# One tile of eight scaled and rounded by ScalarE in the FFN's first stage

## The chip, the cores and the metric

The kernel runs on one core of one Trainium2 chip. The metric is the device time of one execution, in microseconds (us). Engines are named as the profile names them: PE is TensorE, PEld its weight loads, DVE is VectorE, ACT is ScalarE, POOL is GpSimd, SP is the engine that issues most transfers.

## The reference: what is computed

A residual graph layer over 10,000 nodes of 1,024 features is followed by a residual quantised feed-forward network (FFN). Only the first half of the FFN matters here. Cut to it:

```python
def _quant_act_int8(x):                       # QMAX = 127, QMIN = -128
    amax = jnp.maximum(jnp.quantile(jnp.abs(x), 1.0 - 0.005), EPS)
    s = QMAX / amax
    q = jnp.clip(jnp.round(x * s), QMIN, QMAX) / s
...
h = _layernorm(x, ln_g, ln_b)
h = _qlinear(h, w1)                           # int8 activations times ternary weights, 1024 to 64
h = jax.nn.gelu(h, approximate=False)
out = _qlinear(h, w2)                         # the quantile of gelu's output is needed first
```

Each row of h is scaled by s, rounded to a whole number, bounded to -128..127, multiplied with a ternary 64 x 1024 matrix and sent through gelu.

## The kernel before, in words

The 10,000 rows are cut into 79 tiles of 128 rows (the last has 16), numbered 0 to 78. The kernel is a sequence of stages, each a block that all engines enter and leave together. The graph layer takes most of the time. Then a search on DVE finds the quantile amax. Then comes the stage that this case is about, which I call the h stage; its tiles and semaphores begin with `h_`. After it, a second search (during which SP loads forty tiles of x) and the output stage follow.

In the h stage every tile t passes through these steps:

- SP loads it from memory into one of eight slots of `h2_buf` (named `h_in` in the profile), slot t mod 8, as soon as tile t-8 has left that slot (L1380).
- DVE's first pass, `rounded` (L1478): in place, times kap[0] (which is 127 / amax), plus MAGIC = 1.5 * 2^23. Adding that constant in fp32 rounds to a whole number.
- DVE's second pass, `bounded` (L1485): minus MAGIC, minimum with 127, written as bf16 to `qs` (`h_q`), one of four slots. It waits until PE has turned tile t-4.
- PE, `turn` (L1409): eight 128x128 transposes into PSUM (`h_pT`).
- ACT's copy (L1451): relu(x + 128) from PSUM to `qt` (`h_qT`), 128x1024 bf16.
- PE, `hidden` (L1418, L1420): nine matmuls into half of `h_pu`; the first takes the 128 out again.
- For each pair of tiles ACT computes gelu (L1442) into G and its absolute value (L1445) into `h_abs`; DVE keeps the largest 8 of each half row (`largest`, L1494 and L1495); POOL copies these into `cand2` (L1399).

Each engine executes its own list in order. On DVE the step of tile t is: first pass of t+1, second pass of t and, if t is odd, `largest` for the pair (t-5, t-4). On ACT the step of tile t is: copy of t and, if t is odd, gelu and absolute value of the pair (t-3, t-2). On PE it is: turn(t+2), hidden(t). `tiles_over` runs tiles 0 to 7 written out, then a loop of eight turns of eight tiles (8 to 71), then tiles 72 to 78 written out. The engines are tied only by counting semaphores: s_r (first pass done), s_q (second pass done), s_T (turned), s_qt (copied), s_u (multiplied), s_G, s_A, s_top, s_c.

Of the kernel before, what the change touches and what calls it, by code (L numbers as in the profile page):

```python
# [24 lines left out]
ACT = mybir.ActivationFunctionType  # L25
# [3 lines left out]
P = 128  # L29
N, D, H, E = 10000, 1024, 64, 12500  # L30
DC = D // P
TILES = -(-N // P)
# [11 lines left out]
MAGIC = 1.5 * 2.0 ** 23  # L44
# [37 lines left out]
def after(eng, sem, n):  # L82

    if not isinstance(n, int) or n > 0:
        eng.wait_ge(sem, n)
# [34 lines left out]
def build(nc, x_in, src_in, dst_in, w_in, b_in, lng_in, lnb_in, w1_in, w2_in, out):  # L120
# [9 lines left out]
    def sb(ctx, name, shape, dt=F32):  # L130
        return ctx.enter_context(nc.sbuf_tensor(name, shape, dt))

    def ps(ctx, name, shape, dt=F32):
        return ctx.enter_context(nc.psum_tensor(name, shape, dt))

    def sem(ctx, name):
        return ctx.enter_context(nc.semaphore(name))
# [20 lines left out]
    kap = sb(top, "kap", [P, 8])  # L158
# [1025 lines left out]
    h2_buf = sb(first, "h_in", [P, 8, D])  # L1184
    h2_in = [sem(first, f"h_loaded{i}") for i in range(8)]
# [148 lines left out]
    with ExitStack() as top2:  # L1334
        with ExitStack() as c:
# [6 lines left out]
            w1sumf = sb(c, "h_w1sumf", [P, H])  # L1342
            neg = sb(c, "h_neg", [P, P], BF16)
            pos = sb(c, "h_pos", [P, 1])
            pT = [ps(c, f"h_pT{i}", [P, D], BF16) for i in range(4)]
            pu = [ps(c, f"h_pu{i}", [P, 512]) for i in range(2)]
            s_id, s_kap, s_r, s_q, s_T, s_qt, s_u, s_G, s_A, s_top, s_c, s_dve = (sem(c, "h_" + n) for n in (
# [3 lines left out]
            with nc.Block() as block:  # L1351
# [14 lines left out]
                def place(t):  # L1366

                    return t.c % 8, t.i + t.c // 8 if t.m == 8 else t.c // 8
# [15 lines left out]
                @block.gpsimd  # L1384
                def _(pool):
                    nc.gpsimd.memset(identb[:, :], 0.0).then_inc(s_id, 1)
                    nc.gpsimd.memset(cand2[:, :], 0.0).then_inc(s_id, 1)
                    nc.gpsimd.memset(G[:, GC - P:GC], 0.0).then_inc(s_id, 1)
                    nc.gpsimd.memset(neg[:, :], -128.0).then_inc(s_id, 1)
                    nc.gpsimd.memset(pos[:, :], 128.0).then_inc(s_id, 1)  # L1390
                    pool.wait_ge(s_id, 5)
                    nc.gpsimd.affine_select(out=identb[:, :], in_=identb[:, :], compare_op=ALU.not_equal, fill=1.0, base=0,
                                            pattern=[[-1, P]], channel_multiplier=1).then_inc(s_id, 1)

                    def keep(t):

                        rows, n = (H, 8) if t.last else (P, 16)
                        wait_alone(pool, s_top, t.half + 1)
                        nc.gpsimd.tensor_copy(cand2[0:rows, bass.ds(t.half * 16, n)], top16[0:rows, t.po, 0:n]).then_inc(s_c, 1)  # L1399

                    tiles_over(pool, lambda t: keep(t) if t.odd or t.last else None)

                @block.tensor
                def _(pe):
                    def turn(t):
                        pe.wait_ge(s_q, t.t + 1)
                        after(pe, s_qt, t.t - 3)
                        for d in range(DC):
                            last = nc.tensor.matmul(pT[t.slot][:, d * P:(d + 1) * P], qs[:, t.slot, d * P:(d + 1) * P],  # L1409
                                                    identb[:, :], start=True, stop=True, is_transpose=True)  # L1410
                        last.then_inc(s_T, 1)

                    def hidden(t):

                        pe.wait_ge(s_qt, t.t + 1)
                        after(pe, s_G, t.half - 1)
                        rows = slice(t.odd * H, (t.odd + 1) * H)
                        nc.tensor.matmul(pu[t.po][rows, 0:P], w1sum[:, :], neg[:, :], start=True, stop=False)  # L1418
                        for d in range(DC):
                            last = nc.tensor.matmul(pu[t.po][rows, 0:P], w1T[:, d, :], qt[:, t.slot, d * P:(d + 1) * P],  # L1420
                                                    start=False, stop=(d == DC - 1))
                        last.then_inc(s_u, 1)

                    def both(t):
                        if t.plus(2).within(0, TILES):
                            turn(t.plus(2))
                        hidden(t)

                    pe.wait_ge(s_id, 6)
                    pe.wait_ge(s_kap, 1)  # L1430
                    turn(Tile(0, 0))
                    turn(Tile(0, 1))
                    tiles_over(pe, both)

                @block.scalar
                def _(act):
                    def gelu(t):

                        rows, n = (H, TAIL) if t.last else (P, P)
                        wait_alone(act, s_u, 2 * t.half + (1 if t.last else 2))  # L1440
                        g = G[0:rows, bass.ds(t.half * P, n)]
                        nc.scalar.activation(g, pu[t.po][0:rows, 0:n], ACT.Gelu, scale=kap[0:rows, 1:2]).then_inc(s_G, 1)  # L1442
                        after(act, s_top, t.half - 1)
                        wait_alone(act, s_G, t.half + 1)
                        nc.scalar.activation(ga[0:rows, t.po, 0:n], g, ACT.Abs).then_inc(s_A, 1)  # L1445

                    def step(t):
                        act.wait_ge(s_T, t.t + 1)
                        after(act, s_u, t.t - 3)

                        nc.scalar.activation(qt[:, t.slot, :], pT[t.slot][:, :], ACT.Relu, bias=pos[:, 0:1]).then_inc(s_qt, 1)  # L1451
                        if t.odd and t.plus(-2).within(0, TILES):
                            gelu(t.plus(-2))

                    act.wait_ge(s_id, 6)
                    act.wait_ge(s_kap, 1)
                    tiles_over(act, step)
                    gelu(Tile(0, 77))
                    gelu(Tile(0, 78))

                @block.vector
                def _(dve):
                    v = nc.vector
                    st = Steps(dve, s_dve)

                    st.link(v.tensor_scalar(kap[:, 2:3], amax[:, 0:1], EPS_Q, None, ALU.max))
                    st.link(v.reciprocal(kap[:, 3:4], kap[:, 2:3]))
                    st.link(v.tensor_scalar(kap[:, 0:1], kap[:, 3:4], QMAX, None, ALU.mult))
                    st.link(v.reciprocal(kap[:, 3:4], kap[:, 0:1]))
                    st.link(v.tensor_tensor(kap[:, 1:2], kap[:, 3:4], gam[:, 0:1], ALU.mult))  # L1470
                    st.link(v.tensor_reduce(w1sumf[:, :], w1T[:, :, :].rearrange("p k h -> p h k"), AX, ALU.add))
                    v.tensor_copy(w1sum[:, :], w1sumf[:, :]).then_inc(s_kap, 1)
                    dve.wait_ge(s_id, 6)

                    def rounded(t):
                        s, turn = place(t)
                        dve.wait_ge(h2_in[s], 16 * turn + 16)
                        v.tensor_scalar(h2_buf[:, s, :], h2_buf[:, s, :], kap[:, 0:1], MAGIC, ALU.mult, ALU.add)\  # L1478
                            .then_inc(s_r, 1)

                    def bounded(t):

                        dve.wait_ge(s_r, t.t + 1)
                        after(dve, s_T, t.t - 3)
                        v.tensor_scalar(qs[:, t.slot, :], h2_buf[:, place(t)[0], :], -MAGIC, QMAX, ALU.add, ALU.min).then_inc(s_q, 1)  # L1485

                    def largest(t):

                        after(dve, s_c, t.half - 1)
                        wait_alone(dve, s_A, t.half + 1)  # L1490
                        if t.last:
                            v.max(top16[0:H, t.po, 0:8], ga[0:H, t.po, 0:TAIL]).then_inc(s_top, 1)
                        else:
                            v.max(top16[:, t.po, 0:8], ga[:, t.po, 0:HALF])  # L1494
                            v.max(top16[:, t.po, 8:16], ga[:, t.po, HALF:P]).then_inc(s_top, 1)  # L1495

                    def step(t):
                        if t.plus(1).within(0, TILES):
                            rounded(t.plus(1))
                        bounded(t)  # L1500
                        if t.odd and t.plus(-4).within(0, TILES):
                            largest(t.plus(-4))

                    rounded(Tile(0, 0))
                    tiles_over(dve, step)
                    for k in (75, 77, 78):
                        largest(Tile(0, k))
# [248 lines left out]
```

## Time and profile before

| | us |
|---|---|
| median of 3 runs | 1450.02 (1449.73 to 1452.18) |
| profiled execution, its own time | 1456.81 |
| span of that execution, first to last instruction | 1455.1 |
| h stage, from DVE's first pass of tile 0 to its last instruction | 1125.5 to 1243.4 |
| DVE busy over the span | 85% |
| ACT busy over the span | 51% |
| PE busy over the span | 79% |

The profiled execution is 6.8 us above the median of the runs. Durations and starts are read from that one execution. The shares over the whole span are averages over stages with different limits; they say nothing of the h stage, which has to be read by itself.

### The profile page before, as it was taken

The page shows a single profiled execution, that of the slowest core. Times are in us where ns is not written, and L with a number is a line of the kernel's source. Part 1 is how long each engine was busy: PE and PEld are TensorE (multiplying, and loading weights), DVE is VectorE, ACT ScalarE, POOL GpSimd, SP SyncE. Part 2 cuts the span into 40 slices and gives each one's busy share as a digit, 9 for nine tenths or more (in the row PEclk, how much of TensorE's full clock was granted, in tenths as well). Part 3 has the DMA queues.
Part 4 walks back from the last instruction along what each step waited for, and adds up shares of the span by engine and source line. Part 5 has one row for each costly group of instructions (what it writes and reads, how often), then busy time and mean ns, then how long its engine had stood idle before and what let it go on. Part 6 is the DMA issues. An engine that isn't in the chain of part 4 may idle for free. (4 is left out here: it accounts for less than half of the span.)

```text
span 1455.1 us, 24852 instructions
## 1 busy us (share of the span) xinstructions
PE 1148.3 (79%) x7475; PEld 631.7 (43%) x7475; DVE 1234.8 (85%) x2598; ACT 737.3 (51%) x969; POOL 619.6 (43%) x387
## 2 busy tenths in 40 slices
PE   1659999999999999999999999999900888213232
PEld 1535554555555555555555555555500666100000
DVE  8656799988999899988998889888657999778887
ACT  7335475656566666665666566656410899100000
POOL 1126555565656565656565656565520233000000
PEclk9779999999999999999999999999955899655555
DMA  4134344444444444444444444443230898789999
GB/s 162 31 105 144 129 147 131 152 162 145 163 154 158 145 159 144 159 144 159 144 159 144 159 144 159 144 159 117 87 129 6 319 379 314 308 332 403 404 415 391
DMA packets 77577, 273.14 MB, mean 188 GB/s; under 512 B 11068, under 2 KB 11076, under 8 KB 77540
## 3 DMA queue, kind: packets, MB, share of 16 engines
q1 hardware_dynamic: 59236, 210.74, 40.8%
q10 hardware_dynamic: 11264, 40.97, 6.9%
q0 software_dynamic: 7040, 21.00, 4.7%
q8 instruction: 17, 0.28, 0.1%
q14 instruction: 20, 0.16, 0.0%
HBM read 149.74 MB, written 122.92 MB: 187 GB/s over the span
## 5 line engine op out<-in xcount | busy, mean ns | idle before, releaser
L868 PE MATMUL prod<-Whi,yhi 128*128 128x512 f16 x1264 | 376.6, 380 | 0.7 <-DVE ylo L957 0.7
L868 PE MATMUL prod<-Wlo,yhi 128*128 128x512 f16 x1264 | 376.5, 380 | 0.0
L868 PE MATMUL prod<-Whi,ylo 128*128 128x512 f16 x1264 | 376.3, 380 | 0.0
L746 POOL TENSOR_TENSOR hs<-hs,lng 128x1024 f32<-128x1024 f32 x79 | 188.9, 2391 | 102.5 <-ACT hs L798 101.6
L739 POOL TENSOR_TENSOR zglo<-zg,zghi 128x1024 f16<-128x1024 f32 x40 | 85.3, 2132 | 279.0 <-ACT zghi L773 249.2
L748 POOL TENSOR_TENSOR hs<-hs,lnb 128x1024 f32<-128x1024 f32 x79 | 188.8, 2390 | 6.2
L868 PEld LDWEIGHTS prod<-Wlo,yhi 128*128 128x128 f16 x1264 | 123.6, 98 | 149.6 <-issue 0.6
L868 PEld LDWEIGHTS prod<-Whi,ylo 128*128 128x128 f16 x1264 | 123.6, 98 | 149.6 <-issue 0.6
L868 PEld LDWEIGHTS prod<-Whi,yhi 128*128 128x128 f16 x1264 | 120.4, 98 | 131.6 <-issue 1.1
L852 PE MATMUL zT<-ident,z 128*128 128x128 f32 x632 | 148.6, 280 | 20.2 <-POOL zglo L739 17.2
L921 DVE SCALAR_TENSOR_TENSOR mask<-vs,brk 128x1024 f32<-128x1024 f32 (+1 forms) x75 | 150.8, 2011 | 1.9 <-ACT vs L807 1.9
L853 PE MATMUL zT<-hit,zghi 128*128 128x128 f16 x632 | 139.5, 221 | 0.0
L854 PE MATMUL zT<-hit,zglo 128*128 128x128 f16 x632 | 139.4, 221 | 0.0
L943 DVE SCALAR_TENSOR_TENSOR x<-prod,dout,xs 128x1024 f32<-128x1024 f32 x79 | 101.1, 1279 | 35.5 <-PE prod L868 31.4
L798 ACT ACTIVATE hs<-x,cf_e 128x1024 f32<-128x1024 f32 x79 | 98.1, 1242 | 65.3 <-DVE cf_e L963 65.3
L1694 PE MATMUL o_po<-w2T,o_q 64*128 64x512 bf16 x158 | 45.0, 614 | 104.4 <-DVE o_q L1720 104.4
L789 ACT ACTIVATE yhi<-zT 128x1024 f16<-128x1024 f32 x79 | 80.2, 1016 | 83.1 <-PE zT L854 83.0
L763 ACT ACTIVATE z<-xs,cf_x 128x1024 f32<-128x1024 f32 x79 | 97.9, 1239 | 44.6 <-DVE cf_x L915 44.2
L1451 ACT ACTIVATE h_qT<-h_pT,h_pos 128x1024 bf16<-128x1024 bf16 x79 | 85.9, 1106 | 61.7 <-PE h_pT L1409 60.0
L923 DVE MAX8 top<-mask 128x8 f32<-128x1024 f32 (+1 forms) x79 | 97.0, 1228 | 7.1
L852 PEld LDWEIGHTS zT<-ident,z 128*128 128x128 f32 x632 | 89.4, 141 | 29.8 <-issue 20.9
L957 DVE TENSOR_TENSOR ylo<-zT,yhi 128x1024 f16<-128x1024 f32 x79 | 94.6, 1198 | 8.2 <-ACT yhi L789 8.1
(269 smaller groups left out, 1887.8 us busy)
## 6 DMA issues: line engine op xcount, KB each, us to landing
xs<-in_x SPq DMA_DIRECT2D x78, 512.0 KB, 4.5
x_rows<-x SPq DMA_DIRECT2D x78, 512.0 KB, 2.9
h_rows<-hs SPq DMA_DIRECT2D x78, 512.0 KB, 4.5
h_in<-h_rows SPq DMA_DIRECT2D x78, 512.0 KB, 5.3
x_resident<-x_rows SPq DMA_DIRECT2D x40, 512.0 KB, 14.9
out_rows<-x_resident ACTq DMA_DIRECT2D x40, 512.0 KB, 5.7
o_x<-x_rows SPq DMA_DIRECT2D x38, 512.0 KB, 6.6
out_rows<-o_x ACTq DMA_DIRECT2D x38, 512.0 KB, 6.7
```

The lines of the kernel that those rows point to most:

```text
L746: nc.gpsimd.tensor_tensor(hs[:, b.slot, :], hs[:, b.slot, :], lng[:, :], ALU.mult).then_inc(S["h1_ready"], 1)
L748: nc.gpsimd.tensor_tensor(hs[:, b.slot, :], hs[:, b.slot, :], lnb[:, :], ALU.add).then_inc(S["h2_ready"], 1)
L763: nc.scalar.activation(z32[:, t.odd, :], xs[:, t.slot, :], ACT.Identity, bias=cf["x"][:, t.slot, 1:2], scale=cf["x"][:, t.slot, 0:1]).then ...
L798: nc.scalar.activation(hs[:, b.slot, :], x1[:, b.odd, :], ACT.Identity, bias=cf["e"][:, b.slot, 1:2], scale=cf["e"][:, b.slot, 0:1]).then_ ...
L852: nc.tensor.matmul(o, z32[:, t.odd, dd], ident[:, :], start=True, stop=False, is_transpose=True)
L853: nc.tensor.matmul(o, zghi[:, t.po, dd], sel, start=False, stop=False)
L854: last = nc.tensor.matmul(o, zglo[:, t.po, dd], sel, start=False, stop=True)
L868: last = nc.tensor.matmul(prod[t.odd][:, hh], y[:, t.odd, dd], W[:, d, hh], start=(d == 0 and y is yhi and W is Whi), stop=(d == DC - 1 an ...
L921: st.link(v.scalar_tensor_tensor(out=mask[0:rows, :], in0=v_in[0:rows, :], scalar=brk[0:rows, 1:2], in1=v_in[0:rows, :], op0=ALU.is_le, op ...
L923: st.link(v.max(top8[0:rows, t.slot, :], mask[0:rows, :]))
L943: v.scalar_tensor_tensor(out=x1[:, b.odd, :], in0=prod[b.odd][:, :], scalar=dout[:, bass.ds(b.t, 1)], in1=xs[:, b.slot, :], op0=ALU.mult, ...
L957: v.tensor_tensor(ylo[:, t.odd, :], zT[t.odd][:, :], yhi[:, t.odd, :], ALU.subtract)\
```

## The change

In every group of eight tiles, the one with t mod 8 = 4 (tiles 4, 12, ..., 76: ten of the 79) gets its first pass from ACT in place of DVE. ACT does it in place, as Identity with scale kap[0] and bias MAGIC (a new 128x1 tile, `magic`, which POOL fills at the start of the stage), right after its copy of the tile two before (t mod 8 = 2). A new semaphore s_ra tells DVE that it is done. DVE's second pass of such a tile waits for s_ra; for the others the number that it waits for on s_r is counted anew, as s_r now counts seven tiles of eight.

```diff
@@ gpsimd
+                    nc.gpsimd.memset(magic[:, :], MAGIC).then_inc(s_id, 1)
-                    pool.wait_ge(s_id, 5)
+                    pool.wait_ge(s_id, 6)
@@ scalar
                         if t.odd and t.plus(-2).within(0, TILES):
                             gelu(t.plus(-2))
+                        if t.c % 8 == 2:
+                            rounded_by_act(t.plus(2))
+
+                    def rounded_by_act(t):
+                        s, turn = place(t)
+                        act.wait_ge(h2_in[s], 16 * turn + 16)
+                        nc.scalar.activation(h2_buf[:, s, :], h2_buf[:, s, :], ACT.Identity, bias=magic[:, 0:1],
+                                             scale=kap[:, 0:1]).then_inc(s_ra, 1)
@@ vector
+                    def by_act(t):
+                        return t.c % 8 == 4
 ...
                     def bounded(t):
-                        dve.wait_ge(s_r, t.t + 1)
+                        _, turn = place(t)
+                        if by_act(t):
+                            dve.wait_ge(s_ra, turn + 1)
+                        else:
+                            dve.wait_ge(s_r, 7 * turn + t.c % 8 + (1 if t.c % 8 < 4 else 0))
                         after(dve, s_T, t.t - 3)
 ...
                     def step(t):
-                        if t.plus(1).within(0, TILES):
+                        if t.plus(1).within(0, TILES) and not by_act(t.plus(1)):
                             rounded(t.plus(1))
                         bounded(t)
```

The first place is ACT's list inside the loop, from its copy of the tile with t mod 8 = 1 to that of the tile with t mod 8 = 3. Line numbers of the changed kernel are higher; `h_qT` is the copy, G and `h_abs` are gelu and absolute value. Before:

```order
L1451 ACTIVATE h_qT<-h_pT1,h_pos 128x1024
L90 ISA
L1442 ISA
L1442 ACTIVATE G<-h_pu1,kap 128x128
L85 REGISTER_ALU
L1445 ACTIVATE h_abs<-G 128x128
L1448 REGISTER_ALU
L85 REGISTER_ALU
L1451 ACTIVATE h_qT<-h_pT2,h_pos 128x1024
L1448 REGISTER_ALU
L1451 ACTIVATE h_qT<-h_pT3,h_pos 128x1024
```

And in the changed kernel, from the absolute value on:

```order
L1448 ACTIVATE h_abs<-G 128x128
L1451 REGISTER_ALU
L85 REGISTER_ALU
L1454 ACTIVATE h_qT<-h_pT2,h_pos 128x1024
L1462 ISA
L1463 ACTIVATE h_in<-h_in,h_magic,kap 128x1024
L1451 REGISTER_ALU
L1454 ACTIVATE h_qT<-h_pT3,h_pos 128x1024
```

A third 128x1024 instruction now stands between two copies that were neighbours.

The second place is DVE's list inside the loop, from `largest` in the step t mod 8 = 1 to `largest` in the step t mod 8 = 3. Before:

```order
L1495 MAX h_top<-h_abs 128x8
L1478 TENSOR_SCALAR h_in<-h_in,kap 128x1024
L1483 REGISTER_ALU
L85 REGISTER_ALU
L1485 TENSOR_SCALAR h_q<-h_in 128x1024
L1478 TENSOR_SCALAR h_in<-h_in,kap 128x1024
L1483 REGISTER_ALU
L1485 TENSOR_SCALAR h_q<-h_in 128x1024
L85 REGISTER_ALU
L1494 MAX h_top<-h_abs 128x8
```

And in the changed kernel, going on to the second pass of the tile with t mod 8 = 4:

```order
L1513 MAX h_top<-h_abs 128x8
L1492 TENSOR_SCALAR h_in<-h_in,kap 128x1024
L1501 REGISTER_ALU
L85 REGISTER_ALU
L1503 TENSOR_SCALAR h_q<-h_in 128x1024
L1501 REGISTER_ALU
L1503 TENSOR_SCALAR h_q<-h_in 128x1024
L85 REGISTER_ALU
L1512 MAX h_top<-h_abs 128x8
L1513 MAX h_top<-h_abs 128x8
L1492 TENSOR_SCALAR h_in<-h_in,kap 128x1024
L1499 REGISTER_ALU
```

Between the second passes of the tiles 2 and 3 of the eight, one first pass is gone; the rest of DVE's list is the same.

## Rows read from the trace of the kernel before

**Rows 1.** First line of the page.

```profile
span 1455.1 us, 24852 instructions
```

**Rows 2.** Busy time by windows, a middle stretch of the h stage.

```profile
core 0: us, PE busy (x) PEld busy (x) DVE busy (x) ACT busy (x) POOL busy (x), PEclk, DMA share, GB/s
1185.00:1205.00 20.00, 17.64 (x246) 14.03 (x244) 20.00 (x44) 19.01 (x29) 6.71 (x8) 1.00 0.98 363
```

**Rows 3.** Groups of instructions, 1185.74 to 1230.54: busy, mean ns | idle before.

```profile
L1451 ACT ACTIVATE h_qT<-h_pT,h_pos 128x1024 bf16<-128x1024 bf16 x33 | 35.8, 1106 | 0.8 <-issue 0.7
L1478 DVE TENSOR_SCALAR h_in<-h_in,kap 128x1024 f32<-128x1024 f32 x33 | 24.4, 739 | 0.0
L1485 DVE TENSOR_SCALAR h_q<-h_in 128x1024 bf16<-128x1024 f32 x33 | 22.5, 682 | 0.0
```

**Rows 4.** Timeline of DVE (start, us, line): tiles 36, 37, 41, 44.

```profile
1180.11 0.68 DVE L1485 TENSOR_SCALAR h_q<-h_in 128x1024 bf16<-128x1024 f32 x1
1180.71 0.74 DVE L1478 TENSOR_SCALAR h_in<-h_in,kap 128x1024 f32<-128x1024 f32 x1
...
1181.37 0.68 DVE L1485 TENSOR_SCALAR h_q<-h_in 128x1024 bf16<-128x1024 f32 x1
...
1187.01 0.68 DVE L1485 TENSOR_SCALAR h_q<-h_in 128x1024 bf16<-128x1024 f32 x1
...
1191.31 0.68 DVE L1485 TENSOR_SCALAR h_q<-h_in 128x1024 bf16<-128x1024 f32 x1
```

**Rows 5.** Timeline of ACT: copies of 36 and 37; gelu; copies of 42 and 43.

```profile
1181.67 2.21 ACT L1451 ACTIVATE h_qT<-h_pT,h_pos 128x1024 bf16<-128x1024 bf16 x2
...
1189.51 0.37 ACT L1442 ACTIVATE G<-h_pu,kap 128x128 f32 x1
...
1189.96 0.31 ACT L1445 ACTIVATE h_abs<-G 128x128 f32 x1
...
1190.18 2.12 ACT L1451 ACTIVATE h_qT<-h_pT,h_pos 128x1024 bf16<-128x1024 bf16 x2
```

**Rows 6.** Timeline of PE: turn of tile 36.

```profile
1180.84 0.62 PE L1409 MATMUL h_pT<-h_ident,h_q 128*128 128x128 bf16 x8 [0.28 <-DVE h_q L1485]
```

**Rows 7.** Line L763, graph layer: ns min/median/max, first and last start.

```profile
L763 ACT ACTIVATE z<-xs,cf_x x79: 1229/1241/1248, 80.7 to 1025.4; 128x1024 f32<-128x1024 f32 x79
```

**Rows 8.** Timeline at the stage's end: DVE released by ACT.

```profile
1240.26 0.31 ACT L1445 ACTIVATE h_abs<-G 128x128 f32<-128x128 f32 x1
...
1240.67 0.23 DVE L1494 MAX8 h_top<-h_abs 128x8 f32<-128x64 f32 x1 [1.74 <-ACT h_abs L1445]
```

**Rows 9.** Timeline at the stage's start: copies 0 to 2, copy 3, first largest.

```profile
1128.76 3.49 ACT L1451 ACTIVATE h_qT<-h_pT,h_pos 128x1024 bf16<-128x1024 bf16 x3 [58.38 <-PE h_pT L1409]
...
1133.08 1.11 ACT L1451 ACTIVATE h_qT<-h_pT,h_pos 128x1024 bf16<-128x1024 bf16 x1 [0.82 <-PE h_pT L1409]
...
1136.24 0.23 DVE L1494 MAX8 h_top<-h_abs 128x8 f32<-128x64 f32 x1 [2.44 <-ACT h_abs L1445]
```

**Rows 10.** Windows of 2 us, columns as in rows 2.

```profile
1136.00:1138.00 2.00, 0.09 (x3) 0.10 (x3) 1.76 (x5) 2.00 (x3) 0.64 (x1) 1.00 0.99 401
1138.00:1140.00 2.00, 1.98 (x27) 1.54 (x28) 2.00 (x6) 1.89 (x5) 0.56 (x1) 0.90 0.60 207
1140.00:1142.00 2.00, 2.00 (x19) 1.63 (x18) 2.00 (x5) 1.68 (x3) 0.69 (x1) 0.50 0.94 299
```

**Rows 11.** Timeline: two turns on PE, then largest on DVE.

```profile
1137.91 0.62 PE L1409 MATMUL h_pT<-h_ident,h_q 128*128 128x128 bf16 x8 [1.91 <-DVE h_q L1485]
...
1140.89 1.03 PE L1409 MATMUL h_pT<-h_ident,h_q 128*128 128x128 bf16 x8
...
1145.55 0.23 DVE L1494 MAX8 h_top<-h_abs 128x8 f32<-128x64 f32 x1 [0.81 <-issue]
```

**Rows 12.** DMA issues in 1143 to 1228 us: count, KB, us to landing.

```profile
h_in<-h_rows SPq DMA_DIRECT2D x60, 512.0 KB, 5.3
```

**Rows 13.** Timeline: POOL's last constant at the stage's start.

```profile
1124.55 0.29 POOL L1392 TENSOR_SCALAR_AFFINE_SELECT h_ident<-h_ident 128x128 bf16<-128x128 bf16 x1 [0.15 <-POOL h_pos L1390]
```

**Rows 14.** Timeline: the next stage's first transfers.

```profile
1243.74 6.29 SPq L1530 DMA_DIRECT2D x_resident<-x_rows  x11
```

More of the change, by code:

```diff
@@ L1344, in build @@
             pos = sb(c, "h_pos", [P, 1])
+            magic = sb(c, "h_magic", [P, 1])
+            s_ra = sem(c, "h_rounded_by_act")
             pT = [ps(c, f"h_pT{i}", [P, D], BF16) for i in range(4)]
@@ L1427, in both @@
                         hidden(t)
-                    pe.wait_ge(s_id, 6)
+                    pe.wait_ge(s_id, 7)
                     pe.wait_ge(s_kap, 1)
@@ L1453, in step @@
                             gelu(t.plus(-2))
-                    act.wait_ge(s_id, 6)
+                        if t.c % 8 == 2:
[5 more added lines that the diff above has]
+                                             scale=kap[:, 0:1]).then_inc(s_ra, 1)
+                    act.wait_ge(s_id, 7)
                     act.wait_ge(s_kap, 1)
@@ L1472, in _ @@
                     v.tensor_copy(w1sum[:, :], w1sumf[:, :]).then_inc(s_kap, 1)
-                    dve.wait_ge(s_id, 6)
+                    dve.wait_ge(s_id, 7)
+                    def by_act(t):
+                        return t.c % 8 == 4
                     def rounded(t):
```

## The prediction

> **What bounds the kernel now.** The change touches the h stage alone, about 118 us of a span of 1455.1 us [rows 1], so I read that stage and not the page's shares. First the windows: in 20 us of its middle DVE is busy for all 20.00 us, ACT for 19.01 and PE for 17.64 at full granted clock [rows 2]. DVE sets the pace and ACT is only 5% behind it; the page's 51% for ACT over the span hides this. The groups show the same from the other side: neither of DVE's two passes has any idle time before it, at 739 and 682 ns each, and ACT's 33 copies wait for 0.8 us together [rows 3]. DMA moves 363 GB/s there [rows 2], but a load lands 5.3 us after its issue [rows 12], while its slot is free for about 8.5 us before the first pass wants it (seven tiles of 1.40 us, less one of each pass). Transfers don't hold anybody.
>
> Then the timeline, for the length of one turn of eight tiles. Tile numbers come from counting DVE's second passes in it. That of tile 36 starts at 1180.11 and that of tile 44 at 1191.31 [rows 4]: 11.20 us per eight tiles. Instructions of one engine overlap a little, so what counts is start to start: from 1180.11 to 1180.71 a second pass takes 0.60, from 1180.71 to 1181.37 a first pass 0.66 [rows 4]. An ACT copy takes 1.01: two of them, the second 1.11 long, end 2.12 after the first starts [rows 5]. Gelu to absolute value is 0.45 and absolute value to the next copy 0.22, 0.67 for a pair of tiles [rows 5]. So ACT's own work in a turn of eight is 4 x (2.02 + 0.67) = 10.76 us of the 11.20. It has 0.44 us to spare per turn.
>
> **What the change does, part by part.**
>
> Removed: ten first passes on DVE, 0.66 us each. On DVE alone a turn would go from 11.20 to 10.54.
>
> Added on ACT: ten 128x1024 fp32 activations, SBUF to SBUF, each with a scale and a bias read from a column. The h stage has none. The nearest row is L763 of the graph layer, Identity with the same shapes, types and two column operands: 1241 ns [rows 7]. The stage's own copy, 1106 ns [rows 3], has bf16 data from PSUM and one column operand; it is the lower bound, and 1248 ns, L763's longest, the upper one. I take 1.24, since L763 is the same instruction in every respect, and 1.14 of it from start to start, as the copies overlap by 0.10.
>
> On that choice between 1.11 and 1.24 the Trainium skill, page "ScalarE: Activation LUTs", section "What ACT_TABLE_LOAD costs", has a rule: each column operand of an activation adds about 93 ns to 186 ns plus 0.833 ns per element. By it the new instruction would take 1225 ns, and the sum below would be 0.15 us smaller over the ten; L763's row agrees within 16 ns.
>
> First bound, ACT by itself: 10.76 + 1.14 = 11.90 us per turn against 11.20. ACT becomes busier than DVE ever was, 0.70 us per turn more. Ten rounded tiles have nine turns between them (4 to 12, ..., 68 to 76), so 6.3 us.
>
> Second, the new wait. ACT rounds tile t+2 only after its copy of t, and that copy depends on DVE's second pass of t, so a loop DVE - PE - ACT - DVE closes. Followed from the second pass of one ACT tile (36) to that of the next (44), with the times of before for what stays in order:
>
> - second pass of 36 to second pass of 41, DVE alone with nothing removed: 1187.01 - 1180.11 = 6.90 [rows 4];
> - second pass of 41 over PE's turn, copy of 41, gelu and absolute value to the copy of 42: 1190.18 - 1187.01 = 3.17 [rows 4, 5];
> - the copy of 42 until ACT's next instruction: 1.01;
> - the rounding of 44 by ACT: 1.24;
> - hand-over to DVE. An ACT instruction that ends at 1240.26 + 0.31 = 1240.57 releases DVE at 1240.67, 0.10 [rows 8]; DVE to PE it is 0.05 (1180.11 + 0.68 to 1180.84) [rows 4, 6]. I take 0.08.
>
> The sum is 12.40 us, 1.20 more than 11.20, and longer than ACT's own 11.90, so this loop sets the pace. During it DVE stands before the second pass of 44 with all of its later work queued behind: the second passes that PE waits for, and the semaphore on which SP issues loads. The 0.66 that DVE saves falls exactly in this stall and buys nothing: it arrives 0.66 earlier at a gate that opens later.
>
> After the gate, does ACT keep up, so that the 3.17 stays as measured? Counted from the start of the rounding: ACT's copies of 43 and (after gelu) 44 start at 1.14 and 2.82. DVE starts second pass 44 at 1.32, and its copy can start 1.40 later: second pass 37 at 1181.37 to copy 37 at 1181.67 + 2.21 - 1.11 = 1182.77 [rows 4, 5]. That is 2.72, so ACT is the later one by 0.10; two odd tiles further DVE is (its 1.40 pitch is longer than ACT's 1.345), well before the next rounding. The 3.17 may be off by 0.1.
>
> The first tile, 4, is apart. Copies 0 to 2 end at 1132.25 [rows 9]; the rounding starts at 1132.15, so copy 3 starts at 1133.29 instead of 1133.08. DVE waits at 1136.24 for the first absolute value anyway, 2.44 us long [rows 9], and both second passes that the rounding delayed fit into that wait. Cost: 0.2 us.
>
> POOL's extra memset delays the identity matrix, done at 1124.84 [rows 13]. The first that needs POOL's constants is DVE's first pass of tile 0, at 1125.5 (the stage's first instant in the table), 0.66 us later. The added memset is of one column, and POOL's last constant, a whole matrix, took 0.29; bounded by that, the addition is hidden. The semaphore arithmetic is of the sequencer's kind and runs ahead of DVE; I cost it at nothing, and since DVE stands at the gate in each turn, a few hundredths there would vanish too. The extra wait of ACT for its load costs nothing: the load was due earlier for DVE.
>
> **The sum:** 9 x 1.20 + 0.2 = 11.0 us. Nothing later takes it back: the next stage, whose first transfers start at 1243.74 [rows 14], is entered by all engines together. The profiled execution would go from 1456.81 to 1467.8. It lies 6.8 us above the median of the runs, so a run would take 1450.0 + 11.0 = 1461.0 us.
>
> **The rivals.**
>
> *Only ACT's own work counts.* If the loop is looser than I add it up (a copy that starts earlier because PE turns earlier), the floor is ACT's list: 9 x 0.70 + 0.2 = 6.5, 1456.5 us. For it: the 3.17 contains an ACT that was itself nearly full. Against: every link was measured end to end.
>
> *PE's clock falls.* While DVE stands at the gate PE has nothing to turn: its next turn comes at about 1.56 + 1.01 + 1.24 + 0.08 + 0.73 = 4.62 us after the second pass of tile t (t mod 8 = 2), and its earlier work (two turns and two groups of nine matmuls, back to back, at 0.62 each from 0.73 on [rows 6]) is done after 3.2 us: an estimated gap of 1.4 us in each turn of eight. In the trace the regular gaps of 0.28 us leave the clock alone, while after the one gap of 1.91 us [rows 11] the granted clock fell from 1.00 to 0.50, 2.4 to 1.2 GHz [rows 10]. A turn then took 1.03 in place of 0.62 us, and DVE lost 0.81 us right after [rows 11]. 1.4 lies between 0.28 and 1.91, nearer to the latter, but PE is dense on both sides of it. With a fall in each turn the cost per turn would be 0.4 (the slower turn on the loop) to 1.2 (both): 4 to 11 us more, about 1468. A fall in some turns is likelier than in all. The Trainium skill, page "TensorE: Matmul & The Clock Gate", section "A second HAM failure mode: psum-queue depth-cycling", tells of a kernel whose clock went up and down because PE idled briefly between groups of matmuls; by that rule the time would be this rival's, and the trace has just one such fall to speak for it. Conversely, the fall that the trace has could vanish, as PE's gap near tile 6 becomes shorter: 0.8 us less.
>
> *ACT has room, and the kernel gets faster.* DVE had been the bound, and without ten first passes the stage would end 6.6 us sooner: 1443.4 us. It decides at the price of the ACT instruction: it would have to fit in the 0.44 us that ACT has to spare, and even then the loop would need it near zero. Every ACT instruction of 128x1024 in the trace takes 1.1 us or more [rows 3, 7]. Only a reading error of mine on who waits would bring it about. No change within 0.2% (2.9 us, about what a measurement can tell) would need a price of some 0.4 us on the loop.
>
> **How the numbers follow.** The loop as added up, 1457.5 to 1464: 0.63. ACT's own work alone, 1455 to 1457.5: 0.13. Clock falls in several turns, 1464 to 1472: 0.14. No change: 0.05. Faster: 0.05. The likeliest gives 1461.0. The range of 8 in 10 is 1455.5 to 1467: it leaves out the signs other than slower (0.10) and the worst of the clock. Slower by over 0.2% has 0.90.
>
> **What the changed profile would show.** ACT busy near 20 of 20 us only if the floor holds; by my loop it is 11.90 / 12.40, 96%. The rounding near 1.24 us, ten of them. DVE idle before L1503, released by ACT, some 1.7 us in each of nine turns (12.40 - 10.54 = 1.86), about 17 us in all, and next to none elsewhere. Second passes of ACT tiles 12.4 us apart. PE's granted clock at 1.00 in the middle, with gaps of 1.4 us. Wrong would be: turns of 11.9 (the floor), PE turns of 1.03 us in the middle (the clock), or a rounding shorter than 1.1 us.

## The result and the profile after

The changed kernel takes 1462.45 us (median of 4 runs, 1462.02 to 1463.85) against 1450.8 us for the kernel before on the same chip (1449.73 to 1452.18): ratio 1.0081, 95% interval 1.0064 to 1.0099. It is slower, by 11.65 us; 1461.0 was forecast. Two executions of experiment 4 (1659 and 2211 us) and one of the kernel before beside experiments 5 to 8 (1598 us) ran at a lower granted clock than all others and are left out of the ratios below.

The profiled execution of after has a time of its own of 1462.02 us, near its median, and that of before lay 6 us above its own. The two spans (1460.3 against 1455.1 [rows 1]) therefore say little, and I compare the h stage. From DVE's first pass of tile 0 to the next stage's first memset on DVE it took 118.35 us before (1125.47 to 1243.82) and takes 128.54 now (1121.70 to 1250.24): 10.2 us more. The remaining 1.4 us of the 11.65 lie within the spread of the kernel before from one execution to the next.

Windows of 20 us in the stage (start:end and length; busy us and instruction count of PE, PEld, DVE, ACT, POOL; PE's granted clock; DMA share; GB/s), as in [rows 2]:

```profile
1165.00:1185.00 20.00, 15.58 (x217) 12.47 (x218) 16.57 (x36) 18.94 (x30) 5.98 (x7) 1.00 0.96 337
1185.00:1205.00 20.00, 16.38 (x229) 12.94 (x226) 17.06 (x38) 18.98 (x28) 6.63 (x7) 1.00 0.94 343
```

DVE fell from 20.00 to about 17 of 20 us. ACT stayed where it was, at 19.0: it does more per tile, and fewer tiles pass in 20 us. DVE is clearly not full now. For ACT the share decides nothing: in late_early below, where ACT's own list sets the pace, it is busy hardly more, 19.12 us.

```profile
1185.00:1205.00 20.00, 15.55 (x219) 12.41 (x217) 17.08 (x38) 19.12 (x28) 7.48 (x7) 1.00 0.95 359
```

Whether a loop of waits or ACT's list sets the pace has to be read from the order of the instructions.

The new instruction, its ten durations (min/median/max in ns) and, from the list of waits of 1125 to 1256, two of DVE's waits (us in total, times, longest):

```profile
L1463 ACT ACTIVATE h_in<-h_in,h_magic,kap x10: 1227/1227/1229, 1128.4 to 1241.3; 128x1024 f32<-128x1024 f32 x10
```

```profile
DVE h_q L1503 <- ACT h_in L1463: 12.5, 10, 2.1
...
DVE h_top L1512 <- issue: 4.6, 8, 0.7
```

DVE stands ten times before its second pass for ACT's rounding, and eight times before `largest`, where before it had stood once in the middle of the stage [rows 11]. The second line names no releaser ("issue"); below I show what it is.

The turn of eight on DVE, ACT and PE, from the second pass of tile 36 to that of 52 (second passes are now L1503, first passes L1492, copies L1454, `largest` L1512):

```profile
1180.62 0.69 DVE L1503 TENSOR_SCALAR h_q<-h_in 128x1024 bf16<-128x1024 f32 x1 [1.16 <-ACT h_in L1463]
...
1187.54 0.68 DVE L1503 TENSOR_SCALAR h_q<-h_in 128x1024 bf16<-128x1024 f32 x1
...
1189.05 1.28 DVE L1503 TENSOR_SCALAR h_q<-h_in 128x1024 bf16<-128x1024 f32 x2
...
1190.49 0.31 ACT L1448 ACTIVATE h_abs<-G 128x128 f32 x1
...
1190.71 1.10 ACT L1454 ACTIVATE h_qT<-h_pT,h_pos 128x1024 bf16<-128x1024 bf16 x1
1190.89 0.23 DVE L1512 MAX8 h_top<-h_abs 128x8 f32<-128x64 f32 x1 [0.56 <-issue]
...
1191.71 1.23 ACT L1463 ACTIVATE h_in<-h_in,h_magic,kap 128x1024 f32<-128x1024 f32 x1
1192.84 1.10 ACT L1454 ACTIVATE h_qT<-h_pT,h_pos 128x1024 bf16<-128x1024 bf16 x1
1193.06 0.69 DVE L1503 TENSOR_SCALAR h_q<-h_in 128x1024 bf16<-128x1024 f32 x1 [1.16 <-ACT h_in L1463]
...
1193.81 0.62 PE L1412 MATMUL h_pT<-h_ident,h_q 128*128 128x128 bf16 x8 [1.53 <-DVE h_q L1503]
```

```profile
1205.49 0.69 DVE L1503 TENSOR_SCALAR h_q<-h_in 128x1024 bf16<-128x1024 f32 x1 [1.16 <-ACT h_in L1463]
```

A turn takes 1193.06 - 1180.62 = 12.44 us and the next 12.43; before it was 11.20 [rows 4]. The links of the loop can be read off: second pass of 36 to that of 41, 6.92; to the copy of 42, 3.17; to the rounding of 44, 1.00; the rounding, 1.23; the hand-over, 0.12. DVE stands 1.16 at the gate and 0.56 before `largest`, 1.72 per turn. PE's gap before the turn of 44 is 1.53, and its turn takes 0.62 at a granted clock of 1.00.

The second wait is new, and its chain is in the same rows. Step t on DVE ends with the `largest` of the pair (t-5, t-4). Its absolute value comes on ACT behind the copy of t-2, and that copy hangs on DVE's own second pass of t-2. In the step of tile 43 that is: second pass of 41 at 1187.54, absolute value from 1190.49 to 1190.80, `largest` at 1190.89, a chain of 3.35 us. In the kernel before the same `largest` follows the second pass of 41 (1187.01 [rows 4]) after 3.38:

```profile
1190.39 0.22 DVE L1494 MAX8 h_top<-h_abs 128x8 f32<-128x64 f32 x1
```

The absolute value ended there at 1189.96 + 0.31 = 1190.27 [rows 5], 0.12 earlier; now, where DVE waits for it, the distance is 0.09. So before the change this tie had a slack of only 0.03 us, with no idle time to show it. The idle time of 0.56 is counted from the end of a pass; from start to start, as passes overlap by 0.08, DVE loses 0.64 there. The 0.66 that it no longer works is almost wholly a wait in the same place.

### The profile page after: what moved, and what is told of

Its sections match the earlier page's. It is cut to its first block and busy times, and to the rows that moved or that the text cites. A ratio compares the mean times of both kernels' runs of the same rounds, so it can differ in the third digit from the quotient of the medians.

```text
span 1460.3 us, 24861 instructions
## 1 busy us (share of the span) xinstructions
PE 1143.6 (78%) x7475; PEld 628.2 (43%) x7475; DVE 1229.1 (84%) x2588; ACT 748.0 (51%) x979; POOL 622.6 (43%) x388
## 5 line engine op out<-in xcount | busy, mean ns | idle before, releaser
L789 ACT ACTIVATE yhi<-zT 128x1024 f16<-128x1024 f32 x79 | 80.3, 1016 | 82.0 <-PE zT L854 81.9
L763 ACT ACTIVATE z<-xs,cf_x 128x1024 f32<-128x1024 f32 x79 | 97.8, 1239 | 45.1 <-DVE cf_x L915 44.5
L1454 ACT ACTIVATE h_qT<-h_pT,h_pos 128x1024 bf16<-128x1024 bf16 x79 | 86.4, 1107 | 60.9 <-PE h_pT L1412 58.2
L923 DVE MAX8 top<-mask 128x8 f32<-128x1024 f32 (+1 forms) x79 | 97.0, 1228 | 7.1
```

The costliest lines, as they stand in the source:

```text
L763: nc.scalar.activation(z32[:, t.odd, :], xs[:, t.slot, :], ACT.Identity, bias=cf["x"][:, t.slot, 1:2], scale=cf["x"][:, t.slot, 0:1]).then ...
L923: st.link(v.max(top8[0:rows, t.slot, :], mask[0:rows, :]))
```

## The experiments

Ratios are to the kernel before on the same chip, with 95% intervals; "turn" is the time per eight tiles, from one DVE pass or ACT rounding to its like eight tiles on, in the middle of the stage. The **loop theory** (A) is the prediction's: DVE waits at a gate that ACT opens late, because ACT's rounding stands behind copies that hang on DVE. The **load theory** (B) is its first rival: ACT's list is too long. The diffs are against the changed kernel except where said.

**1. early: ACT rounds two tiles sooner,** so that the gate is open when DVE comes.

```diff
-                        if t.c % 8 == 2:
-                            rounded_by_act(t.plus(2))
+                        if t.c % 8 == 0 and t.plus(4).within(0, TILES):
+                            rounded_by_act(t.plus(4))
```

> The same ten tiles are rounded by ScalarE, but each rounding stands two tiles earlier in ScalarE's list (right after the copy of tile t-4 instead of t-2). Theory A (the loop VectorE - PE - ScalarE - VectorE sets the 12.44 us per eight tiles): the loop is cut, the second passes of the ScalarE tiles no longer wait, and only ScalarE's own list is left, 10.76 + 1.13 = 11.9 us per eight tiles, so about 6.5 us over the kernel before, 1457. Theory B (what is paid is ScalarE's load wherever it stands): 12.4 us per eight tiles and 1462 as in the changed kernel.

1460.16 against 1451.65, 1.0058 (1.0044 to 1.0071). ACT's roundings stand 12.30 apart (1175.65 to 1187.95), and the wait at the gate is gone. DVE waits before `largest` instead:

```profile
1178.62 0.23 DVE L1512 MAX8 h_top<-h_abs 128x8 f32<-128x64 f32 x1 [1.68 <-issue]
```

Neither theory had this size: 12.30 us lies between the 11.90 and the 12.4 that were expected, and the time between 1457 and 1462.

**2. act_load: the load alone.** The same ACT instruction works on spare memory, DVE does all passes, there is no gate.

```diff
-                        nc.scalar.activation(h2_buf[:, s, :], h2_buf[:, s, :], ACT.Identity, bias=magic[:, 0:1],
-                                             scale=kap[:, 0:1]).then_inc(s_ra, 1)
+                        nc.scalar.activation(spare[:, 0, :], spare[:, 1, :], ACT.Identity, bias=magic[:, 0:1],
+                                             scale=kap[:, 0:1])
...
```

> VectorE does all 79 first passes again and waits for nothing new; ScalarE executes the same ten 128x1024 fp32 activations at the same places, but on spare memory (their result is unused). Theory A: ScalarE's load without the gate gives 11.9 us per eight tiles, about +6.5 us, 1457. Theory B: 12.4 us per eight tiles, 1462. If ScalarE had room that could be used (the rival on the other side), 11.2 us and 1451.

1461.61, 1.0074 (1.0061 to 1.0087), turn 12.21 (DVE's second passes at 1164.14 and 1176.35). DVE's only large wait is again the one before `largest`, 13.8 us in 12 times. So ACT's 1.13 us lengthen the turn by 1.0 although DVE has lost no work. The loop theory had expected 11.9 and 1457, so this missed; the time is the load theory's 1462 and can't be told from that of the changed kernel (1.0074 against 1.0081). By their times these first two runs do not decide between the theories; experiments 9 and 10 do.

**3. gate_only: the gate alone.** ACT signals with an instruction of one column; DVE makes the ten tiles in one pass (times kap, minimum with 127), which leaves their rounding out.

```diff
-                        nc.scalar.activation(h2_buf[:, s, :], h2_buf[:, s, :], ACT.Identity, bias=magic[:, 0:1],
-                                             scale=kap[:, 0:1]).then_inc(s_ra, 1)
+                        nc.scalar.activation(small[:, 0:1], magic[:, 0:1], ACT.Identity).then_inc(s_ra, 1)
...
```

> The gate without the load: VectorE leaves out the first pass of the ten tiles and takes scale and bound in one pass (left out: the rounding to whole numbers in these tiles), but that pass still waits for an instruction of ScalarE behind its copy of tile t-2, which now has one column (some 0.25 us). Theory A: the loop is 6.90 + 3.17 + 1.01 + 0.25 + 0.08 = 11.4 us per eight tiles, so about 2 us more than before, 1452.5, in spite of ten passes fewer. Theory B: no load, so ScalarE's list of 10.8 to 10.9 us per eight tiles is the bound, some 3 us less than before, 1448.

1453.36, 1.0011 (1.0002 to 1.0021), turn 11.45 (1165.38 to 1176.83), within 0.05 of what the loop gives.

**4. no_pass: neither gate nor load.** As in 3, without ACT's call and without the wait.

```diff
-                        if t.c % 8 == 2:
-                            rounded_by_act(t.plus(2))
...
-                            dve.wait_ge(s_ra, turn + 1)
...
```

> Neither gate nor load: as gate_only, but nothing is added on ScalarE and VectorE waits for nothing new (left out: the rounding to whole numbers in ten tiles). It shows the most that the removal of ten first passes can bring. VectorE alone would need 10.54 us per eight tiles, ScalarE 10.76: both theories expect about 10.8, 3.5 to 4 us less than before, 1447.

1452.45, 0.9998 (0.9988 to 1.0009), turn 11.23. This missed: it is the change at a price of nothing, and it gains nothing. DVE's rows, `largest` (here L1516) and two one-pass tiles, in two stretches:

```profile
1184.99 0.23 DVE L1516 MAX8 h_top<-h_abs 128x8 f32<-128x64 f32 x1 [0.55 <-issue]
...
1185.92 0.74 DVE L1503 TENSOR_SCALAR h_q<-h_in,kap 128x1024 bf16<-128x1024 f32 x1
```

```profile
1197.15 0.74 DVE L1503 TENSOR_SCALAR h_q<-h_in,kap 128x1024 bf16<-128x1024 f32 x1
```

Of the 0.66 us removed, 0.55 is idle time before `largest`, 0.63 from start to start; 0.03 is the slack, and a one-pass tile takes 0.06 longer than a second pass (0.74 against 0.68). That gives 11.20 - 0.03 + 0.06 = 11.23. Hence **theory C**: DVE is tied to ACT by the absolute values with next to no slack (the expectations below put it at 0.1 us, the rows at 0.03), and ACT's own list per turn is longer than the 10.76 of the prediction. The next runs loosen that tie.

**5. late: the kernel before,** with `largest` one pair later and four buffers of absolute values.

```diff
-                        after(act, s_top, t.half - 1)
+                        after(act, s_top, t.half - 2)
...
-                        after(dve, s_c, t.half - 1)
+                        after(dve, s_c, t.half)
...
-                        if t.odd and t.plus(-4).within(0, TILES):
-                            largest(t.plus(-4))
+                        if t.odd and t.plus(-6).within(0, TILES):
+                            largest(t.plus(-6))
...
```

> The kernel before, with one thing changed: VectorE takes the largest values of a pair of tiles one pair later (in the step of tile t those of pair t-7, t-6 in place of t-5, t-4), with four buffers for the absolute values. Theory C says that two engines are tied by this step: VectorE waits in it for ScalarE's absolute value, which hangs on VectorE's own second pass 1.5 tiles earlier, so that neither can run ahead of the other by more than some 0.1 us. In the kernel before VectorE has no idle time, so looser is worth nothing here: 11.2 us per eight tiles, 1451.5. If something else than VectorE's own list set the pace, it would be faster.

1447.17 against 1451.1, 0.9974 (0.9964 to 0.9984), turn 11.12 (1187.33 to 1198.45). I expected no change. The stage (1119.53 to 1234.32, 114.79 us) is 3.6 us shorter: the waits of 2.44 [rows 9] and 0.81 [rows 11] near its start are gone, 3.25 together. It beats both kernels, and no complete version of this study does better.

**6. late_no_pass: 4 and 5 together,** the rounding of ten tiles left out again.

> The looser step together with no_pass (ten first passes left out, and with them the rounding in ten tiles; nothing on ScalarE). no_pass alone stayed at 11.23 us per eight tiles. Theory C: with the tie loosened the passes that were taken off VectorE come back as time, down to ScalarE's own list, 10.8 to 10.9 us per eight tiles, 3 us less than before, 1448.5. Rival D: ScalarE's list with its waits is 11.2 us whatever VectorE does; then 11.2 and 1451.5.

1448.14, 0.9975 (0.9964 to 0.9986), turn 10.96:

```profile
1185.85 0.75 DVE L1503 TENSOR_SCALAR h_q<-h_in,kap 128x1024 bf16<-128x1024 f32 x1
```

```profile
1196.81 0.75 DVE L1503 TENSOR_SCALAR h_q<-h_in,kap 128x1024 bf16<-128x1024 f32 x1
```

DVE alone would need 10.54. So with the tie loosened the removed passes shorten the turn by 0.16 (11.12 to 10.96), not by 0.66, and in the time nothing of it shows: the stage is as long as that of late, 114.79 us, and the two ratios agree. ACT sets the pace, with one gap left in its list, in this row of the same kernel:

```profile
1184.45 0.31 ACT L1448 ACTIVATE h_abs<-G 128x128 f32 x1
1184.94 2.12 ACT L1454 ACTIVATE h_qT<-h_pT,h_pos 128x1024 bf16<-128x1024 bf16 x2 [0.18 <-issue]
```

The copy starts 0.49 after the absolute value instead of 0.21. This comes once in eight tiles, with no releaser, where the loop goes back. It is tied to the going back and not to the tile's place in the eight: the copy of tile 72, the first one written out behind the loop, has no gap:

```profile
1228.27 0.31 ACT L1448 ACTIVATE h_abs<-G 128x128 f32 x1
1228.48 2.12 ACT L1454 ACTIVATE h_qT<-h_pT,h_pos 128x1024 bf16<-128x1024 bf16 x2
```

A pair of tiles takes 2.67 when ACT waits for nothing, so its list is 4 x 2.67 + 0.28 = 10.96.

**7. late_early: 1 and 5 together,** neither the gate's loop nor the tie.

> The looser step together with early (ten tiles rounded by ScalarE, two tiles ahead, so that no second pass waits for it). early alone has 12.3 us per eight tiles. Theory C: both ties are gone, ScalarE's own list is left, 10.76 + 1.13 = 11.9 us per eight tiles, about 6.5 us over before, 1458. Rival D (ScalarE's list costs 0.44 more than I add up): 12.3, 1461.5.

1458.26, 1.0046 (1.0029 to 1.0063), turn 12.10 (1189.58 to 1201.68). That is 10.96 + 1.13. The floor that the prediction had put at 11.90 is 12.09. DVE still waits at the gate, 1.2 us in each turn, which was not expected; but ACT has no gap except the one of 0.18, so its list sets the pace and DVE's wait is only what DVE has left over.

**8. late_by_pool: GpSimd does the ten first passes,** in the looser step.

```diff
+                        nc.gpsimd.tensor_scalar(h2_buf[:, s, :], h2_buf[:, s, :], kap[:, 0:1], MAGIC, ALU.mult, ALU.add)\
+                            .then_inc(s_ra, 1)
...
```

> The looser step, and the ten first passes are done by GpSimd in place of ScalarE, some four tiles ahead of their use. GpSimd is idle for most of this stage; its nearest row is a tensor_tensor of the same size, 2.39 us. Theory C, if GpSimd and VectorE don't disturb each other: as late_no_pass, 10.8 to 10.9 us per eight tiles, 1448.5, with the full result. If they do disturb each other, VectorE's passes beside the GpSimd instruction are longer by up to its 2.4 us, and it is slower: up to 13 us per eight tiles, 1468.

1448.84, 0.9984 (0.9972 to 0.9996), turn 11.07 (1181.43 to 1192.50). Not better than late. The rows show where the 0.66 went:

```profile
1180.09 2.13 POOL L1407 TENSOR_SCALAR h_in<-h_in,kap 128x1024 f32<-128x1024 f32 x1
...
1181.43 1.34 DVE L1498 TENSOR_SCALAR h_in<-h_in,kap 128x1024 f32<-128x1024 f32 x1
```

One DVE pass that starts beside POOL's takes 1.34 us where its others take 0.74: 0.6 given back. So it is at each of the ten tiles: one DVE pass takes 1.34 to 1.53 us. At six of them another pass lies wholly beside POOL's instruction and keeps its usual length (0.68 to 0.75). By what the two engines disturb each other is not shown.

**9. late_after: the change itself in the looser step.** If the gate's loop sets the pace, the turn stays at 12.4; if ACT's load does, it falls to 12.1.

> The changed kernel with VectorE's looser step for the largest values. The loop theory (VectorE - PE - ScalarE - VectorE through the rounding behind the copy of tile t-2): the loop doesn't pass through that step, so the turn stays at 12.4 us and the second passes of the ScalarE tiles now take the whole wait, 1.7 to 1.8 us each. Load theory: the turn falls to ScalarE's own list as in late_early, 12.1 us.

1464.7 against 1452.95, 1.009 (1.006 to 1.0119), turn 12.43:

```profile
1183.31 0.69 DVE L1503 TENSOR_SCALAR h_q<-h_in 128x1024 bf16<-128x1024 f32 x1 [1.54 <-ACT h_in L1463]
```

```profile
1195.74 0.69 DVE L1503 TENSOR_SCALAR h_q<-h_in 128x1024 bf16<-128x1024 f32 x1 [1.54 <-ACT h_in L1463]
```

The wait has moved from `largest` to the gate (1.54 instead of 1.16), and the turn is the same. In the changed kernel the gate's loop is what counts. The stage is 131.5 us long all the same, 3.0 longer than in the changed kernel: near its start PE's clock falls twice, and two turns there take 13.82 and 14.59.

**10. one_later: the rounding one copy later** on ACT.

```diff
-                        if t.c % 8 == 2:
-                            rounded_by_act(t.plus(2))
+                        if t.c % 8 == 3:
+                            rounded_by_act(t.plus(1))
```

> The changed kernel with each rounding one step later in ScalarE's list: after the copy of tile t-1 and the gelu behind it. ScalarE's load is the same. Loop theory: the loop holds one more copy (1.01 us) and gelu with absolute value (0.67): 12.44 + 1.68 = 14.1 us per eight tiles, nine times 2.9 over before, 1477. Load theory: 12.3 to 12.4 us and 1462, as in early and in the changed kernel.

1489.42, 1.0244 (1.0227 to 1.0261), turn 15.15 (1194.67 to 1209.82). The load is the same and the loop longer, and the kernel is 36.5 us over the kernel before instead of 11.65: the load theory has no place for this. It is also 1.0 more per turn than the loop gave (14.12), and here PE's clock does fall:

```profile
1209.82 0.69 DVE L1503 TENSOR_SCALAR h_q<-h_in 128x1024 bf16<-128x1024 f32 x1 [2.83 <-ACT h_in L1463]
...
1210.57 0.97 PE L1412 MATMUL h_pT<-h_ident,h_q 128*128 128x128 bf16 x8 [3.36 <-DVE h_q L1503]
```

```profile
1165.00:1185.00 20.00, 15.99 (x187) 13.06 (x187) 14.88 (x31) 14.87 (x22) 3.86 (x5) 0.83 0.78 264
```

One turn of this run, from tile 52 to 60, lies wholly at full clock, and it takes 1239.17 - 1225.07 = 14.10, the loop's number. So the 1.0 more of the others is what the slower clock costs:

```profile
1225.00:1239.00 14.00, 9.85 (x136) 7.82 (x136) 10.72 (x23) 11.83 (x17) 3.86 (x4) 1.00 0.83 291
```

```profile
1225.07 0.69 DVE L1503 TENSOR_SCALAR h_q<-h_in 128x1024 bf16<-128x1024 f32 x1 [2.86 <-ACT h_in L1463]
...
1225.82 0.62 PE L1412 MATMUL h_pT<-h_ident,h_q 128*128 128x128 bf16 x8 [3.20 <-DVE h_q L1503]
...
1239.17 0.69 DVE L1503 TENSOR_SCALAR h_q<-h_in 128x1024 bf16<-128x1024 f32 x1 [2.83 <-ACT h_in L1463]
```

**11. two_gates: ACT rounds two tiles of eight.**

```diff
-                        if t.c % 8 == 2:
+                        if t.c % 4 == 2 and t.plus(2).within(0, TILES):
...
```

> Two tiles of eight (19 of the 79) rounded by ScalarE at the same distance. Loop theory: from one such tile to the next, four tiles on, one tile of VectorE (1.26) + 3.17 + 1.01 + 1.24 + 0.08 = 6.76 us, 13.5 per eight tiles, 2.3 more than before, about 21 us over it, 1472. Load theory: 10.96 + 2 x 1.13 = 13.2, and the ties left as they are some 13.4: the two are near each other here; what it tells is whether the price doubles with the number, which neither a fixed cost nor a lost clock would do.

1471.84, 1.0135 (1.0111 to 1.0159), turn 13.56 (1171.25 to 1184.81), 1.12 more for the second tile. The loop gave 13.5, the load theory 13.4: this run shows that the price grows with the number of tiles, and does not separate the two.

**12. half: ACT rounds 512 columns of the tile, DVE the others.**

```diff
-                        nc.scalar.activation(h2_buf[:, s, :], h2_buf[:, s, :], ACT.Identity, bias=magic[:, 0:1],
+                        nc.scalar.activation(h2_buf[:, s, 0:512], h2_buf[:, s, 0:512], ACT.Identity, bias=magic[:, 0:1],
...
```

> ScalarE rounds 512 of the 1024 columns of the ten tiles, VectorE the other 512 in its usual place; order and gate as in the changed kernel. The ScalarE instruction should be 0.43 us shorter (0.81). Loop theory: 12.44 - 0.43 = 12.0 us per eight tiles, 0.8 over before, about 7 us, 1458. Load theory: 10.96 + 0.71 = 11.7 us, 1455.5.

1460.45, 1.0045 (1.0028 to 1.0062). ACT's instruction takes 801 ns, the turn 12.07:

```profile
1180.98 0.69 DVE L1503 TENSOR_SCALAR h_q<-h_in 128x1024 bf16<-128x1024 f32 x1 [0.80 <-ACT h_in L1463]
```

```profile
1193.05 0.70 DVE L1503 TENSOR_SCALAR h_q<-h_in 128x1024 bf16<-128x1024 f32 x1 [0.80 <-ACT h_in L1463]
```

12.44 less the 0.43 by which the instruction is shorter is 12.01: the loop theory's number. The load would give 12.09 - 0.43 = 11.66, and with the tie at `largest` left as it is in early 12.30 - 0.43 = 11.87.

## Why the prediction was right, and where it was not

- **The loop and its sum: right.** 12.40 us per turn was forecast and 12.44 measured, link by link: 6.90 / 6.92, 3.17 / 3.17, 1.01 / 1.00, 1.24 / 1.23, 0.08 / 0.12. late_after, one_later and half show that it sets the pace. The last turn (68 to 76), part of which is written out behind the loop, took only 12.17.
- **The new instruction: 1227 ns,** 1.24 forecast from L763 [rows 7]. The estimate by the rule of the Trainium skill, page "ScalarE: Activation LUTs", section "What ACT_TABLE_LOAD costs", 1225 ns, was the closer of the two here. At 512 columns the same rule gives an estimate of 799, and 801 was measured.
- **The first tile, +0.2: right.** From DVE's first pass of tile 0 to its first `largest` it was 1136.24 - 1125.47 = 10.77 and is 1132.67 - 1121.70 = 10.97.
- **The vanished fall of the clock** was named as 0.8 us in the other direction, and it came: PE's gap near tile 6 is 1.44 instead of 1.91 [rows 11], the clock stays at 1.00 and the wait of 0.81 is gone. 9 x 1.24 + 0.2 - 0.8 = 10.6, and 0.3 less for the last turn; the stage shows 10.2. The forecast of 11.0 had none of the 0.8, of the 0.3 and of the 0.04 more per turn. They cancel in part, so some of the closeness of the total is luck.
- **"Next to none elsewhere": wrong.** The total of DVE's waits is as forecast (1.72 for 1.7 to 1.86), but 0.56 of it stands before `largest`. It did no harm here, since the gate's loop is longer; it hid the next bound.
- **"ACT's own list, 10.76, and with the rounding 11.90": too small.** It is 10.96 and 12.09, mis-sized by 0.2. I had added starts of four pairs, 0.02 too long each, and left out the 0.28 where the loop goes back. So of the 1.24 us per turn, 0.89 is ACT's load (12.09 - 11.20), and the gate's loop adds 0.35. An earlier rounding therefore gives back little: with the tie at `largest` 12.2 to 12.3, without it 12.1.
- **"DVE sets the pace": incomplete.** DVE was full, and yet ten of its passes were worth nothing even for free (no_pass, 11.23 against 11.20). A full engine with 0.03 us of slack in a loop through others is worth that 0.03. The rival of a faster kernel, 1443.4, was thus excluded by more than ACT's price. I had not seen that. The sentence that every ACT instruction of 128x1024 in the trace takes 1.1 us or more holds only for the rows that it names: the ACT instructions of L807 and L789, 128x1024 too, have means of 1041 and 1016 ns. They are still far above the 0.44 us that ACT has to spare.
- **The clock rival: did not happen** at 1.53 us of gap per turn; one_later shows that it exists, at gaps of 3.2 to 3.4, and that a fall costs 1.0 per turn. The trace of before also has a second fall, at 255.5 us in the graph layer behind a PE gap of 3.02 us, which the prediction did not count.

Open is why going back in the loop costs ACT 0.28 us: it was read from rows, with tile 72 as its counterpart, and not tested by a loop of another length. Open too is why late's turn is 0.08 shorter than that of the kernel before.

## What to carry to other kernels

Work moved from a full engine to a less full one costs time if the receiver comes to it only behind something that hangs on the giver: add the loop up link by link before looking at busy shares. Then remove the work for nothing and see what comes back; here that run would have shown first that nothing can. If it is nothing, look for the tie with the least slack (here `largest`, two buffers deep) and loosen that one. Here that brought 0.16 of the 0.66 us per turn, since ACT's list was the next bound.

## What the runs showed of the hardware

- **TensorE's clock and gaps.** Before, it fell after a gap of 1.91 us [rows 10, 11]. In late_after it was down at the end of one of 2.66:

```profile
1157.05 1.03 PE L1412 MATMUL h_pT<-h_ident,h_q 128*128 128x128 bf16 x8 [2.66 <-DVE h_q L1503]
```

```profile
1154.00:1158.00 4.00, 1.34 (x15) 0.99 (x12) 1.70 (x3) 3.74 (x6) 0.00 (x0) 0.81 0.78 314
1158.00:1162.00 4.00, 4.00 (x35) 3.40 (x34) 4.00 (x11) 2.70 (x4) 1.59 (x2) 0.50 0.88 257
```

 The granted clock is 0.50 there, 1.2 in place of 2.4 GHz, and the turn takes 1.03. In the same run a gap of 2.46 at 1171.64 did not bring it down, neither did the 3.20 at 1225.82 in one_later, nor any of the 1.53 in the changed kernel. The length of one gap alone does not decide it.
- **GpSimd beside DVE.** An fp32 128x1024 tensor_scalar took 1.27 to 2.15 us on POOL and lengthened one DVE pass beside it from 0.74 to 1.34 or more, at each of the ten tiles. The work saved on DVE came back as slower work on DVE.
- **Going back in a loop.** On ACT's list it took 0.28 us (0.49 instead of 0.21 from start to start), once per turn of eight tiles.
